# A mixture-of-experts layer on eight cores: 96 weight chunks cast within DRAM ahead of use, and the last two chunks of a pass taken pair by pair

### Which function is being tuned?

```python
# x: 4 x 4096 x 2048; each core has 2048 tokens
x = layernorm(x + attn(x, wq, wk, wv, wo))       # lightning attention, chunked scan, rope
# experts
logits = x @ router_w
expert_idx = argmax(logits); score = sigmoid(max(logits)); xs = x * score
for e in range(8):
    xe = where(expert_idx == e, xs, 0)
    h = silu(xe @ gate_w[e]) * (xe @ up_w[e])     # 2048 -> 2048, twice
    out += where(expert_idx == e, h @ down_w[e], 0)
shared = (silu(x @ shared_gate_w) * (x @ shared_up_w)) @ shared_down_w
x = layernorm(x + out + shared)
```

### What does the change do?

Pass j's chunks 3, 7, 11 and 15 are read as float32 and written as bf16 to a new DRAM buffer (`pc_s`) by GpSimd's queue: 20 during keys and values, 24 during attention, 14 during the output projection, 4 behind it, and the rest three at a time in the shared expert's stage. In the expert passes those chunks are loaded from there. For chunks 14 and 15 of each half the loops change places: a pair of windows takes both chunks before the next pair. Some semaphores are merged: a window group of hT is no longer waited for by itself, and the wait ahead of a down eviction covers the stores of two pairs.

```diff
...
 import contextlib
+import itertools
 import numpy as np
 import ml_dtypes
 import concourse.bass as bass
...
 NW = T // 128 + NE - 1
 NG = 6
 EPS = 1e-5
+
+PCK = (3, 7, 11, 15)
+NPC = 24 * len(PCK)
 K = 1024
 SB0 = 16512
 
...
     xs_s = dram("xs_s", [T, 2048], BF16, "Internal")
     hs_s = dram("hs_s", [4, 128, 8192], BF16, "Internal")
     he_s = dram("he_s", [NG, 128, 8192], BF16, "Internal")
+    pc_s = dram("pc_s", [NPC, 128, 2048], BF16, "Internal")
     y_s = dram("y_s", [NW * 128, 2048], BF16, "Internal")
 
     def at(name, off, width, dt=BF16, parts=128):
...
     s_xss = [sem(f"s_xss{i}") for i in range(2)]
     s_sg = [sem(f"s_sg{i}") for i in range(6)]
     s_ch = [sem(f"s_ch{i}") for i in range(24)]
+    s_pc = [sem(f"s_pc{j}") for j in range(3)]
     s_hss = [sem(f"s_hss{i}") for i in range(2)]
     s_gx = [sem(f"s_gx{i}") for i in range(2)]
     s_hst = [sem(f"s_hst{i}") for i in range(3)]
-    s_hl = [sem(f"s_hl{i}") for i in range(NG)]
-    s_ys = [sem(f"s_ys{i}") for i in range(12)]
+    s_hl = [sem(f"s_hl{i}") for i in range(2)]
+    s_ys = [sem(f"s_ys{i}") for i in range(6)]
     s_dw = [sem(f"s_dw{i}") for i in range(4)]
     s_hsl = [sem(f"s_hsl{i}") for i in range(2)]
     s_x1l = [sem(f"s_x1l{i}") for i in range(2)]
...
 
             ws = range(12) if p == 0 else range(12, NW)
             vs = [t.snap(regs[w], min_val=0, max_val=(NE - 1) * 256) for w in ws]
-            for k in range(16):
-                c = 16 * j + k
-                if p == 0:
+            def mm(k, i):
+                c, w = 16 * j + k, ws[i]
+                if p == 0 and i == 0:
                     t.wait_ge(s_ch[c % 24], 16 * (c // 24 + 1))
-                for i, w in enumerate(ws):
-                    if k == 0 and i % 2 == 0:
-                        if j < 16:
-                            t.wait_ge(dv_h, 64 + max(12 * j + 6 * p - 6 + i // 2 + 1, 0))
-                        elif j == 16 and p == 0:
-                            t.wait_ge(dv_h, 64 + 12 * 15 + 6 + i // 2 + 1)
-                        else:
-                            t.wait_ge(ac_y, 12 * (j - 16) + 6 * p - 6 + i // 2 + 1)
-                    o = (i % 2) * 256
-                    m = t.matmul(pb[i // 2][:, o:o + 256], lhs(w, k),
-                                 ch[c % 24][:, bass.ds(vs[i], 256)],
-                                 start=k == 0 and i % 2 == 0, stop=k == 15,
-                                 skip_group_check=True)
-                    t.free_register(t.to_reg(vs[i] * 2 + (SB0 + choff[c % 24] * K)))
-                    if p == 1 and w == NW - 1:
-                        m.then_inc(pe_ch, 1)
-                    elif k == 15 and i % 2 == 1:
-                        m.then_inc(pe_w, 1)
+                if k == 0 and i % 2 == 0:
+                    if j < 16:
+                        t.wait_ge(dv_h, 64 + max(12 * j + 6 * p - 6 + i // 2 + 1, 0))
+                    elif j == 16 and p == 0:
+                        t.wait_ge(dv_h, 64 + 12 * 15 + 6 + i // 2 + 1)
+                    else:
+                        t.wait_ge(ac_y, 12 * (j - 16) + 6 * p - 6 + i // 2 + 1)
+                o = (i % 2) * 256
+                m = t.matmul(pb[i // 2][:, o:o + 256], lhs(w, k),
+                             ch[c % 24][:, bass.ds(vs[i], 256)],
+                             start=k == 0 and i % 2 == 0, stop=k == 15,
+                             skip_group_check=True)
+                t.free_register(t.to_reg(vs[i] * 2 + (SB0 + choff[c % 24] * K)))
+                if p == 1 and w == NW - 1:
+                    m.then_inc(pe_ch, 1)
+                elif k == 15 and i % 2 == 1:
+                    m.then_inc(pe_w, 1)
+
+            for k in range(14):
+                for i in range(len(ws)):
+                    mm(k, i)
                 if j < 16 or (j == 16 and p == 0):
                     gq = NG * j + 3 * p - 3 + k // 2 - 1
                     if k in (2, 4, 6) and gq >= 0:
                         htrans(gq)
+
+            for i0 in range(0, len(ws), 2):
+                for k in range(14, 16):
+                    for i in range(i0, min(i0 + 2, len(ws))):
+                        mm(k, i)
             for i in range(len(ws)):
                 t.free_register(t.to_reg(vs[i] * 2))
                 t.free_register(t.to_reg(vs[i]))
...
         for j in range(16):
             half(j, 0, xs_ap)
             half(j, 1, xs_ap)
-        for g4 in range(3):
-            t.wait_ge(s_hl[g4], 16)
+        t.wait_ge(s_hl[0], 48)
         t.wait_ge(ac_ht, 16 * NG - 3)
         half(16, 0, hT_ap)
-        for g4 in range(3, NG):
-            t.wait_ge(s_hl[g4], 16)
+        t.wait_ge(s_hl[1], 48)
         t.wait_ge(ac_ht, 16 * NG)
         half(16, 1, hT_ap)
         for j in range(17, 24):
...
                 sm_, cnt = pair_done(16 + j, m)
                 a.wait_ge(sm_, cnt)
                 if j >= 1:
-                    a.wait_ge(s_ys[m], 16 * j)
+                    a.wait_ge(s_ys[m // 2], 32 * j)
                 a.copy(yst[m][:, 0:n], pb[m % 6][:, 0:n]).then_inc(ac_y, 1)
 
         for i in range(16):
...
                          scale=mv[r][:, 3:4]).then_inc(ac_x1, 1)
 
 
+    def wsrc(j, k):
+        return eg_d.ap()[j, k, :, :] if j < 16 else ed_d.ap()[j - 16, k, :, :]
+
     def pool_prog(g):
+        ahead = iter(range(NPC))
+
+        def precast(n):
+
+            for q in itertools.islice(ahead, n):
+                j = q // len(PCK)
+                g.dma_start(pc_s.ap()[q, :, :], wsrc(j, PCK[q % len(PCK)])
+                            ).then_inc(s_pc[j // 8], 16)
+
         g.dma_start(wkv[0][:, :], wkv_d.ap()[0, :, :]).then_inc(s_wkv[0], 16)
         g.dma_start(xw[0][:, :], xw_d.ap()[0, :, :]).then_inc(s_xw[0], 16)
         for i in range(1, 4):
...
         g.wait_ge(pe_kv, 16)
         for h in range(4):
             g.dma_start(wq[h][:, :], wq_d.ap()[h, :, :]).then_inc(s_wq[h], 16)
+        for i in range(17, 32):
+            g.wait_ge(pe_kv, i)
+            precast(1 + (i % 3 == 0))
         g.wait_ge(pe_kv, 32)
         for h in range(4, 8):
             g.dma_start(wq[h][:, :], wq_d.ap()[h, :, :]).then_inc(s_wq[h], 16)
...
                 if b % 4 == 3 and gq < 2:
                     h2 = h + 8
                     g.dma_start(wq[h2 % 8][:, :], wq_d.ap()[h2, :, :]).then_inc(s_wq[h2 % 8], 16)
+                precast((s < 48) * (s % 2))
                 if gq == 3 and hh == 3:
                     q = b % 4
                     g.dma_start(wo[q][:, :], wo_d.ap()[q, :, :]).then_inc(s_wo[q], 16)
...
 
         g.wait_ge(dv_t, 128)
         sg_load(0)
-        g.wait_ge(dv_pr, 64)
+        for i in range(16):
+            g.wait_ge(dv_pr, 4 * i + 4)
+            precast(int(2 <= i))
         g.wait_ge(ac_x1, 16)
         sg_load(1)
         sg_load(2)
+        precast(4)
 
         def gather(w):
             if w == 0:
...
             for w in (2 * (f - 3), 2 * (f - 3) + 1):
                 if w < NW:
                     gather(w)
+            precast(3)
+        precast(NPC)
 
 
         for c in range(384):
...
                 g.wait_ge(dv_h, 64)
             else:
                 g.wait_ge(pe_ch, c - 23)
-            src = (eg_d.ap()[c // 16, c % 16, :, :] if c < 256
-                   else ed_d.ap()[(c - 256) // 16, c % 16, :, :])
+            j, k = c // 16, c % 16
+            if k == PCK[0]:
+                g.wait_ge(s_pc[j // 8], 128 * len(PCK))
+            src = wsrc(j, k)
+            if k in PCK:
+                src = pc_s.ap()[j * len(PCK) + PCK.index(k), :, :]
             g.dma_start(ch[c % 24][:, :], src).then_inc(s_ch[c % 24], 16)
 
 
...
             else:
                 g.wait_ge(pe_w, 11 * 23 + 6)
             g.dma_start(dw[fc][:, :], sd_d.ap()[fc, :, :]).then_inc(s_dw[fc // 4], 16)
-        for m in range(12):
-            g.wait_ge(s_ys[m], 16 * 8)
+        for m in range(6):
+            g.wait_ge(s_ys[m], 32 * 8)
         for i in range(16):
             if i >= 2:
                 g.wait_ge(dv_xs, 16 + i - 1)
...
             n = 512 if w4 < 5 else 384
             y.dma_start(ap(hT[w4], 16 * n, 0, [[n, 15], [1, n]]),
                         bass.AP(he_s, w4 * 128 * 8192, [[8192, 128], [512, 15], [1, n]])
-                        ).then_inc(s_hl[w4], 16)
+                        ).then_inc(s_hl[w4 // 3], 16)
 
         for gq in range(15 * NG):
             j, w4 = gq // NG, gq % NG
...
             y.wait_ge(ac_y, pp + 1)
             y.dma_start(bass.AP(y_s, 2 * m * 128 * 2048 + j * 256,
                                 [[2048, 128], [128 * 2048, n], [1, 256]]),
-                        ap(yst[m], 512, 0, [[256, n], [1, 256]])).then_inc(s_ys[m], 16)
+                        ap(yst[m], 512, 0, [[256, n], [1, 256]])).then_inc(s_ys[m // 2], 16)
 
         for i in range(16):
             if i % 4 == 0 and 2 <= i // 4 + 1 < 4:
```

### What does the profiler show before the change?

One profiled execution on the slowest core, in us unless ns is written; L12 is line 12 of the kernel. 1 busy time (PEld: TensorE's weight loads), 2 busy tenths in 40 slices (PEclk: granted clock), 3 DMA queues, 4 the chain that ended last, 5 costly groups with the idle time before them and its releaser, 6 DMA issues.

```text
span 2937.8 us, 53236 instructions; the slowest of 8 cores (2922.4 to 2937.8 us)
## 1 busy us (share of the span) xinstructions
PE 2658.2 (90%) x16663; PEld 1574.8 (54%) x16814; DVE 714.6 (24%) x1472; ACT 527.1 (18%) x899; POOL 427.8 (15%) x644
## 2 busy tenths in 40 slices
PE   5999889869999999999999999999975988876998
PEld 2444444434544444446676677676754666664443
DVE  2533666634442111110000000000000000000665
ACT  0011444424441000001111111111110101100111
POOL 1001444410000010111121121111110111100100
PEclk9999999979999999999999999999997999988999
DMA  9922221565544334359999999999999999999653
GB/s 154 166 58 44 54 64 34 102 158 173 179 130 94 77 82 98 82 104 168 174 175 172 173 175 173 171 174 175 172 218 193 170 174 175 172 179 206 201 172 129
DMA packets 150190, 421.79 MB, mean 144 GB/s; under 512 B 15168, under 2 KB 68800, under 8 KB 142912
## 3 DMA queue, kind: packets, MB, share of 16 engines
q0 software_dynamic: 74304, 284.75, 58.0%
q1 hardware_dynamic: 75648, 133.63, 14.5%
HBM read 608.90 MB, written 73.70 MB: 232 GB/s over the span
## 4 chain that ended last, share of the span: by engine, by line
PE 63%; DMA 22%; SPq 4%; issue 3%; DVE 3%; POOL 2%; ACT 2%; another core or an unknown queue 1%; DVEq 0%; ACTq 0%; POOLq 0%
PE pb L590 18%; DMA ch<-eg 15%; PE pb L514 15%; PE pb L456 8%; PE pb L645 7%; PE pb L412 4%; SPq L1328 4%; PE pb L360 4%; PE pb L362 3%; DMA y_s<-yst 3%; DMA xw<-xw 1%; DMA hsb<-hs_s 1%; DMA hT<-he_s 1%; POOL vd L1110 1%
## 5 line engine op out<-in xcount | busy, mean ns | idle before, releaser
L590 PE MATMUL pb<-ch,xsT 128*128 x5888 | 786.8, 277 | 60.0 <-DVE hb L917 35.5
L590 PEld LDWEIGHTS pb<-ch,xsT 128*128 128x128 bf16 x5888 | 574.3, 98 | 255.6 <-issue 112.8
L590 PE MATMUL pb<-ch,hT 128*128 x2944 | 395.9, 280 | 97.5 <-ACT yst L1068 51.8
L514 PE MATMUL pb<-x1T,sgw 128*128 128x512 bf16 x1999 | 446.0, 379 | 3.3 <-DVE pre L770 0.7
L590 PEld LDWEIGHTS pb<-ch,hT 128*128 128x128 bf16 x2944 | 291.3, 99 | 201.6 <-issue 127.3
L514 PEld LDWEIGHTS pb<-x1T,sgw 128*128 128x128 bf16 x2048 | 198.1, 98 | 230.4 <-issue 0.7
L917 DVE TENSOR_TENSOR hb<-sge,pb 128x256 bf16<-128x256 f32 x192 | 67.4, 405 | 792.2 <-ACT sge L1050 791.8
L456 PE MATMUL pb<-wo,o_t 128*128 128x512 bf16 x995 | 228.0, 381 | 17.0 <-DMA o_t<-o_s 15.5
L1196 POOL DMA_DIRECT2D ch<-eg x256 | 135.6, 532 | 729.2 <-PE pb L590 650.9
L412 PE MATMUL pb<-xT,wq 128*128 128x512 bf16 x1002 | 231.2, 381 | 3.8 <-POOL vd L1110 2.3
L645 PE MATMUL pb<-dw,hsb 128*128 128x512 bf16 x941 | 206.4, 379 | 1.0
(11 more groups left out here) (137 smaller groups left out, 1912.0 us busy)
## 6 DMA issues: line engine op xcount, KB each, us to landing
ch<-eg POOLq DMA_DIRECT2D x256, 512.0 KB, 36.2
ch<-ed POOLq DMA_DIRECT2D x128, 512.0 KB, 30.2
xres<-xt SPq DMA_DIRECT2D x16, 1024.0 KB, 7.4
out<-outb SPq DMA_DIRECT2D x16, 1024.0 KB, 5.2
y_s<-yst SPq DMA_DIRECT2D x88, 128.0 KB, 25.2
he_s<-hst SPq DMA_DIRECT2D x75, 128.0 KB, 9.6
hT<-he_s SPq DMA_DIRECT2D x5, 1920.0 KB, 24.1
xw<-xw POOLq DMA_DIRECT2D x16, 512.0 KB, 15.7
```

The source lines that it names most:

```text
L514: m = t.matmul(pb[2 * r + m2][:, :], sgw[(2 * f + m2) % 6][:, dc * 128:(dc + 1) * 128], x1T[tb][:, dc * 512:(dc + 1) * 512], start=dc == 0 ...
L590: m = t.matmul(pb[i // 2][:, o:o + 256], lhs(w, k), ch[c % 24][:, bass.ds(vs[i], 256)], start=k == 0 and i % 2 == 0, stop=k == 15, skip_gr ...
```

### What were the times without the change?

| | us |
|---|---|
| median of 3 runs | 3172.94 (2941.57, 3172.94, 3182.29) |
| profiled execution, its own time | 2939.38 |
| its span | 2937.8 |
| TensorE busy | 2658.2 (90%) |
| DMA queue of the casting loads, share of 16 engines | 58.0% |
| other DMA queue | 14.5% |

### What was expected?

The prediction took transfers to bound the expert passes, TensorE needing only about 40 us a pass. It summed 2939 - 85 (gate and up) - 40 (down) - 5 (ending) + 10 (casts), about 2820 us; predicted 2822 us, range 2770 to 2895.

### Faster or slower?

New time over old: 0.984, so faster.

The kernel takes 2895.4 us (median of 4 runs: 2891.9 to 3167.0), the kernel before 3057.3 us (median of 4: 2940.9 to 3182.3). Two of the four runs of before and one of after fell into a state of the chip with a lower granted clock, and such runs are left out of every comparison from here on (which leaves one run each of the kernel with every chunk as bf16 and of the kernel after with constant offsets); without them the ratio is 0.984 (95% interval 0.982 to 0.986), about 47 us off 2941.

A forecast was written before the change was run, and what follows sets the result against it.

The forecast's parts named there:

- 85 of the 117 us: Gate and up passes: 5.3 us saved in each of 16, 85 us in all.
- transfers set the pace of the expert passes: In the 24 expert passes, from 1325 to 2166 us, transfer engines at a share of 1.04 set the pace.
- TensorE could do a pass in about 40 us: Expert passes: 368 matmuls take 54 us and could take about 40, from 37 matmuls in 4 us, 108 ns each.
- the pair-by-pair ending hides evictions, for 5 us: Expert passes: TensorE's eviction waits of 35.5 and 50.7 us get hidden, mostly becoming other waits, so only 5 us gained.
- the down passes gain 40 us: Down passes: 5 us saved in each of 8, 40 us in all.
- the transfers shrink by 5.8 us in a pass: Expert passes: four of sixteen chunks save 4 x 1.45 = 5.8 us of transfer time in a pass.
- 96 casts cost 10 us ahead: Ahead of the expert passes: 300 us of casts fit, but delay loads and stores and occupy GpSimd, costing 10 us.
- The other side: bf16 chunks load nearly as long as cast ones, and casts collide with attention and projection: about 2960 us; slower by over 2% 0.04.

### Why was the prediction wrong?

The forecast was 2822 us, 117 us off 2939; the change took about 47 us off. 85 of the 117 us were to come from the 16 gate and up passes, and these gave 14.5 us.

The main cause of the measured outcome: in the 16 gate and up passes the loads that the change made cheaper were not the only limit. With every chunk loaded as bf16 (DMA share 0.52) such a pass took 52.8 us, after the change 52.9 and before it 53.7. TensorE's own instructions fill that time. Most of the gain, 48 us, comes from the down passes and the change to them, and the casts cost 17 us ahead.

**That transfers set the pace of the expert passes: half right.** It rested on a DMA share of 1.04. That the loads were at their limit is true. In one experiment each window took its slice of a chunk at a constant column offset in place of one from a register, which computes with the wrong experts but needs far fewer instructions of TensorE. In the kernel before with such constant offsets a pass still took 53.4 us, and TensorE waited 128.7 us for chunks. That the loads alone were at their limit is false. The profile before said so in the same waits from which the prediction took the evictions (TensorE waited for; us in total, times, longest; 1325 to 2166 us):

```profile
PE pb L590 <- DMA ch<-eg: 11.9, 13, 2.2
```

Of 841 us it waited 11.9 us for chunks. An engine whose input is short waits for it, and this one hardly did.

**That TensorE could do a pass in about 40 us: the step that failed.** It was extrapolated from one stretch of 4 us with 37 matmuls, and the 147 ns of the mean were put down to the loads. The other stretch that it compared, with 32 matmuls, lies not in the same pass but in the first half of the next, which starts at 1759.2 us. It isn't slow for want of chunks either: from 1706 to 1812 us TensorE waited 0.9 us for them in all. Counted by their starts, the two stretches hold 35 and 30 matmuls, at medians of 112 and 113 ns from one to the next; the slower one also holds four transposes with the waits ahead of them (0.45 us between two matmuls) and a few shorter pauses.

With column offsets from registers TensorE can't get near 40 us: some 11 us of a pass go to instructions that aren't matmuls, and to what follows from them. With constant offsets and chunks in hand the first pass took 41.1 us in place of 51.9, and a down pass 40.5 in place of 51.5. Two rows of after show the instructions (line, its engine's queue, x count, ns of one at least, median, at most):

```profile
L582 PEldq MOVE  x552: 29/29/35, 1346.2 to 2614.7; - x184
...
L595 PEldq ALU_OP  x9384: 32/32/42, 1348.6 to 2637.5; - x200
```

They aren't counted as busy, and look like 29 and 32 ns. Their cost shows in the distance from one to the next. The start of a half in the records of after (us, ns, instruction):

```
1822.973  270  MATMUL            the last of the half before
1822.994   29  MOVE              the first of 12, one for each window's offset
1823.082   29  MOVE
...
1823.997   29  MOVE              the last
1824.084   51  EVENT_SEMAPHORE   the chunk
1824.190   51  EVENT_SEMAPHORE   the PSUM bank
1824.296   36  ALU_OP
1824.393   36  ALU_OP
1824.488  269  MATMUL            the first of this half
1824.701  269  MATMUL
...
1827.784   32  ALU_OP            one for each matmul from the second chunk on
1827.844   95  LDWEIGHTS
1827.875  269  MATMUL
```

Here a move takes 88 ns of the stream, a semaphore wait 106 ns, the two address instructions of a matmul in a half's first chunk 97 ns each, the single one later 60 ns. Averaged over passes 2 to 14 of after, a pass of 53.0 us has 2.9 us in the two gaps ahead of its halves, 6.1 us in the 23 matmuls of first chunks, 3.8 us in those of second chunks, and 40.2 us in the rest, at a median of 112 ns. The second chunks are slow in about every other half, where matmuls are 213 ns apart: behind the gap and the slow first chunk the granted clock falls to its low level, 1.2 GHz. A stretch in which it is there for a part of the time, 0.68 on the mean, in after:

```profile
1748.00:1752.00 4.00, 3.84 (x19) 2.37 (x19) 0.68 0.00 1
```

The first pass with constant offsets has no such gap, and its clock stays at 1.00. Against the first pass of after, its gap is 0.1 us and not 1.3, its first chunks take 2.8 us and not 6.1, its second chunks 2.5 and not 2.8, the rest 35.6 us and not 40.2. Of the last 4.6 us the shorter median explains 1.1, as an estimate (3.5 ns for each of 322 matmuls); the others are longer intervals strewn among the matmuls, which go with the register instructions, but no row says how.

With constant offsets the median is 109 ns. The Trainium skill ("TensorE: Matmul & The Clock Gate", "Back-to-back issue gap") gives N / 2.4 + 2.5 ns as the isolated gap of a matmul of N columns at full clock, from which I estimate 109 ns for 256; the run with constant offsets agrees.

**That the pair-by-pair ending hides evictions, for 5 us: wrong, it brings nothing.** The kernel before with that ending alone took 2928 us, against 2927. The profile puts 36 us of gaps in the gate and up passes down to `hb`, because that semaphore came last before TensorE resumed. (`hb` is VectorE's eviction of a pair.) But the gaps are filled by the moves, and without them the same row shows 1.6 us, with the evictions as they were. In the down passes the long waits for ScalarE's eviction `yst` were waits for the stores behind it, which the casts cured: ScalarE waited 42.8 us for stores before, 43.5 us with the pair-by-pair ending alone, and not at all with the casts alone.

**That the down passes gain 40 us: near in size, by luck.** They gained 48 us, 12.6 of them in the first with the change to it and 35.8 in the other seven, but not as 5 us each: five of the seven were already at TensorE's length and two were 16 and 19 us over it, as stores landed late (25.2 us after their issue, against 9.7 after the change).

**That the transfers shrink by 5.8 us in a pass: right.** With constant offsets, where little else is in the way, a pass took 53.4 us in the kernel before and 47.0 in the kernel after, which is 6.4 us less. It was just not the only thing on the path.

**That 96 casts cost 10 us ahead: 17 us measured.** Without the 44 casts in keys, values and attention the output projection started at 623.0 us, against 636.8 us with them. GpSimd issues 24 of them between the products that attention waits for (count, then us busy and mean ns):

```profile
L1104 POOL DMA_DIRECT2D pc_s<-eg x24 | 12.8, 534 | 0.0
```

GpSimd's 64 products `qh_b` run 4.6 us late at the ninth (against before), 16.9 us late at the 50th, and no further once these issues stop: 0.6 us for each of the 20 issues between. The first 4.6 us seem to arise as attention's decay tables (`qdc`, `dgm`) land late behind the casts of the stage ahead: GpSimd waited 12.6 us for `dgm` there, and not at all before. No run parts the cost of issuing from that of the transfers.

**The other side**, that a ready bf16 chunk loads as slowly as a cast one: false. In the expert passes a packet of 4096 bytes written takes a median of 322 to 324 ns in the trace of before, where it is cast from 8192, and 159 ns in the run that loads every chunk as bf16.

The sum as predicted was -85 - 40 - 5 + 10 us. It came out as -14.5 (passes 0 to 15), -12.6 and -35.8 (passes 16 to 23), 0 for the order, +17.3 ahead and +3.4 behind: -42 us between the profiled spans.

### What carries over to other kernels?

Before a saturated resource is relieved, look at how long the next one waits for it: a share of 1.04 with 12 us of waiting in 841 means that a second limit stands right behind, and the gain ends there. Count an engine's whole instruction stream, with register moves, address arithmetic and semaphore waits by the distance between their starts, and not only what the profile calls busy. When two limits coincide, test each with the other taken away: here relieving the loads gave 47 us, shortening the stream 5 us or nothing, and both 144 us.

### What did the runs show of the hardware?

- Loads at their limit moved the same number of bytes read in a second, cast or not. With constant offsets and float32 alone: 16 x 1.049 MB in 53.4 us, 314 GB/s. With a quarter as bf16: 14.68 MB in 47.0 us, 313 GB/s. The written rates of the same windows differ, 172 and 195 GB/s. The Trainium skill ("HBM Reference", "Specifications (TRN2)") gives some 358 GB/s for each core with both of a pair streaming; even with the stores of these passes, 0.8 MB a pass or some 16 GB/s, the runs stay below that.
- A cast within DRAM is dear: each of the 16 engines has one packet of 32768 bytes written for a chunk, and it takes a median of 4.8 us in the stage of keys and values and 3.4 us in attention. What it saves later is 1.6 us a chunk (6.4 us for four). So it pays only where the engines would be idle.
- A semaphore that "ended" a wait need not have caused it: 36.2 us were put down to an eviction, and 1.6 us were left once the register instructions were gone.
